# A recurrent stack of eight 3x3 convolutions in fp32: inner column products in split float32r form, attention sums in PSUM

### What does this kernel compute?

```python
for idx in range(L):
    x = jax.nn.relu(lax.conv_general_dilated(x, conv_w[idx], (1, 1), 'SAME', dimension_numbers=dn)
                    + conv_b[idx][None, :, None, None])
    seq = x.mean((-2, -1))
    nh, nc = _dsu(seq, ht[0], ct[0], p)
    ht, ct = (nh[None], nc[None])
    h_in, c_in = (ht[-1], ct[-1])
    if idx != 0:
        hx, cx = (h_in[0], c_in[0])
        kh, _ = _dsu(k, hx, cx, p)
        k = k * kh
        pooled = v.mean((-2, -1))
        vh, _ = _dsu(pooled, hx, cx, p)
        v = v * vh[..., None, None]
    x, k, v = _attention(x, k, v)     # x + sum over earlier layers of softmax weight * v
```

### Which lines change?

- The inner products are done in float32r: inner weights and `mid_terms` are each split into a rounded part (`hi`) and a remainder (`lo`), and each matmul becomes three (hi x hi, hi x lo, lo x hi). The outer products stay fp32.
- The hi part of the terms is written by ScalarE, the lo part by GpSimd, each one operation over 784 elements per convolution. The weights get one more rounding and one more subtraction per row of each layer.
- Attention sums: the first sum reads the image from SBUF and writes to a pair of PSUM banks (`blend_ps`), the next ones run in these banks, the last writes back to SBUF.
- The convolution has two pairs of PSUM banks in place of three.
- The two outer products follow each other directly on TensorE.
- Inner terms have 2 buffers in place of 4; layers 2 and 3 are prepared in later slots.

```diff
--- before.py
+++ after.py
@@ -23,8 +23,8 @@
 LANES = 5
 DEPTH = 4
 HEAD = {0: 0, 1: 1, 2: 2, 3: 1, 4: 1, 5: 3, 6: 3, 7: 4}
-PREPARED_IN = {0: 1, 2: 2, 5: 3, 7: 4, 10: 5, 11: 6, 12: 7}
-PAIR = [0, 1, 2, 0, 1, 2, 0, 1]
+PREPARED_IN = {0: 1, 2: 2, 7: 3, 8: 4, 10: 5, 11: 6, 12: 7}
+PAIR = [0, 1] * 4
 SINCE = [next(k for k in range(1, SLOTS + 1) if PAIR[p - k] == PAIR[p]) for p in range(SLOTS)]
 PREP_PAIR = 1
 
@@ -146,7 +146,7 @@
 
 
 def conv_seq_kernel(nc, x, conv_w, conv_b, ih_w1, ih_b1, ih_w2, ih_b2, hh_w1, hh_b1, hh_w2, hh_b2, out):
-    f32 = mybir.dt.float32
+    f32, f32r = mybir.dt.float32, mybir.dt.float32r
     ALU, ACT, AX = mybir.AluOpType, mybir.ActivationFunctionType, mybir.AxisListType
 
     with ExitStack() as ctx:
@@ -160,9 +160,13 @@
 
             return bass.AP(ap.tensor, ap.offset + shift if shift else ap.offset, [list(ap.ap[0])] + dims)
 
-        weight = [sb(f"weight{l}", [128, 3 * TERMS, 128]) for l in range(L)]
-
-        mid_terms = [sb(f"mid_terms{b}", [128, 2, PLANE]) for b in range(DEPTH)]
+        weight = [sb(f"weight{l}", [128, 6, 128]) for l in range(L)]
+        w_hi = [sb(f"w_hi{l}", [128, 6, 128], f32r) for l in range(L)]
+        w_lo = [sb(f"w_lo{l}", [128, 6, 128], f32r) for l in range(L)]
+
+        mid_terms = [sb(f"mid_terms{b}", [128, 2, PLANE]) for b in range(2)]
+        mid_hi = [sb(f"mid_hi{b}", [128, 2, PLANE], f32r) for b in range(2)]
+        mid_lo = [sb(f"mid_lo{b}", [128, 2, PLANE], f32r) for b in range(2)]
         end_terms = [sb(f"end_terms{b}", [128, 2, PLANE]) for b in range(DEPTH)]
         first_product = sb("first_product", [128, PLANE])
 
...
@@ -214,7 +219,8 @@
         h_wide = sb("h_wide", [128, JOINT])
         SEQ = 15
 
-        conv_ps = [ctx.enter_context(nc.psum_tensor(f"conv_ps{b}", [128, 2, 512], f32)) for b in range(3)]
+        conv_ps = [ctx.enter_context(nc.psum_tensor(f"conv_ps{b}", [128, 2, 512], f32)) for b in range(2)]
+        blend_ps = ctx.enter_context(nc.psum_tensor("blend_ps", [128, 2, 512], f32))
         side_ps = ctx.enter_context(nc.psum_tensor("side_ps", [128, 2, 512], f32))
         prep_ps = conv_ps[PREP_PAIR]
         score_ps = side_ps[:, 0, 0:L]
...
@@ -418,20 +428,26 @@
 
             def product(t, m, bank, fresh=False):
 
-                terms, l = (mid_terms if m < 2 else end_terms)[buffer(t)], t.layer
+                l, b = t.layer, two(t)
+                if m < 2:
+                    pairs = ((w_hi[l], mid_hi[b]), (w_hi[l], mid_lo[b]), (w_lo[l], mid_hi[b]))
+                else:
+                    pairs = ((weight[l], end_terms[buffer(t)]),)
                 for row in (1, 0, 2):
                     o0, o1 = max(0, 1 - row), H - max(0, row - 1)
-                    mm = nc.tensor.matmul(
-                        bank[:, o0 * HALF:o1 * HALF], weight[l][:, 3 * m + row, :],
-                        terms[:, m % 2, (o0 + row - 1) * HALF:(o1 + row - 1) * HALF],
-                        start=fresh and row == 1, stop=row == 2, skip_group_check=True)
+                    for k, (w, terms) in enumerate(pairs):
+                        mm = nc.tensor.matmul(
+                            bank[:, o0 * HALF:o1 * HALF], w[:, 3 * (m % 2) + row, :],
+                            terms[:, m % 2, (o0 + row - 1) * HALF:(o1 + row - 1) * HALF],
+                            start=fresh and row == 1 and k == 0, stop=row == 2 and k == len(pairs) - 1,
+                            skip_group_check=True)
                 return mm
 
             def begin(t):
                 if t.gate_image:
                     pe.wait_ge(w_ready, 3 * (t.layer + 1))
                 after(pe, relu_done, t.back(SINCE[t.place]))
-                pe.wait_ge(mid_formed, number(t) + 1)
+                pe.wait_ge(mid_ready, number(t) + 1)
                 product(t, 0, sum_bank(t), fresh=True).then_inc(first_done, 1)
 
             def middle_sum(t):
@@ -525,11 +541,9 @@
                     scores(prev2)
                 if prev is not None:
                     even_end(prev)
+                    odd_end(prev)
                 if own:
                     gate_second(*own[0])
-                if prev is not None:
-                    odd_end(prev)
-                if own:
                     hidden_state(prev2.layer + 1)
                 if len(own) > 1:
                     gate_first(*own[1])
@@ -538,14 +552,15 @@
                 if len(own) > 1:
                     gate_second(*own[1])
                     scores(prev2)
-                if prepared_in(slot) is not None:
-                    prepare(prepared_in(slot))
-                if prepared_in(slot) == L - 1:
-                    pe.wait_ge(w_gathered, 3 * L)
+                l = prepared_in(slot)
+                if l is not None:
+                    after(pe, relu_done, slot.back(2))
+                    prepare(l)
+                if l in (2, L - 1):
+                    pe.wait_ge(w_gathered, 3 * (l + 1))
                     open_diff_bank(PREP_PAIR)
 
             open_diff_bank(0)
-            open_diff_bank(2)
             pe.wait_ge(setup_copied, 4)
             pe.wait_ge(consts_set, 8)
             hidden_state(0)
@@ -561,9 +576,11 @@
                     if n >= 2:
                         act.wait_ge(w_ready, n - 1)
                     taps = prep_ps[:, n % 2, 0:384].rearrange("p (k o) -> p k o", k=3)
-                    nc.scalar.activation(weight[l][:, 6 + r, :], taps[:, 2, :], ACT.Copy)
-                    nc.scalar.activation(weight[l][:, 9 + r, :], taps[:, 0, :], ACT.Copy)
+                    nc.scalar.activation(weight[l][:, r, :], taps[:, 2, :], ACT.Copy)
+                    nc.scalar.activation(weight[l][:, 3 + r, :], taps[:, 0, :], ACT.Copy)
                     nc.scalar.activation(middle[:, n % 2, :], taps[:, 1, :], ACT.Copy).then_inc(w_gathered, 1)
+                    act.wait_ge(w_formed, n + 1)
+                    nc.scalar.activation(w_hi[l][:, r:6:3, :], halves[:, n % 2], ACT.Copy).then_inc(w_rounded, 1)
 
             def hidden_state(m):
                 act.wait_ge(hh_mm, m + 1)
@@ -624,6 +641,12 @@
                 act.wait_ge(max_ready, attending(t) + 1)
                 nc.scalar.activation(weights[:, b, 0:l], score_ps[:, 0:l], ACT.Exp, bias=neg_max[:, b, :],
                                      accum_out=weights[:, b, l:l + 1]).then_inc(exp_ready, 1)
+
+            def round_middle(t):
+                after(act, sum_done, t.back(2))
+                act.wait_ge(mid_formed, number(t) + 1)
+                nc.scalar.activation(mid_hi[two(t)][:, :, :], mid_terms[two(t)][:, :, :], ACT.Copy).then_inc(
+                    mid_rounded, 1)
 
             def form_edges(t):
                 after(act, conv_done, t.back(DEPTH))
@@ -664,6 +687,8 @@
                 attends = prev2 is not None and prev2.layer > 0
                 if joint:
                     joint_relu(slot)
+                if near is not None:
+                    round_middle(near)
                 if cur is not None:
                     copy_first(cur)
                 if joint:
@@ -688,6 +713,7 @@
                     prepare(prepared_in(slot))
 
             first = Task(None, 0, 0)
+            round_middle(first)
             form_edges(first)
             act.wait_ge(setup_transposed, 1)
             nc.scalar.activation(w1[:, :], side_ps[:, 0, 0:2 * R], ACT.Copy).then_inc(setup_copied, 1)
@@ -719,12 +745,15 @@
                     if n:
                         dve.wait_ge(w_ready, n)
                     dve.wait_ge(w_gathered, n + 1)
-                    nc.vector.tensor_tensor(outer, weight[l][:, 6 + r, :], weight[l][:, 9 + r, :], ALU.add)
+                    nc.vector.tensor_tensor(outer, weight[l][:, r, :], weight[l][:, 3 + r, :], ALU.add)
                     nc.vector.tensor_scalar(half_middle, middle[:, n % 2, :], 0.5, None, ALU.mult).then_inc(prep_link, 1)
                     dve.wait_ge(prep_link, n + 1)
-                    nc.vector.scalar_tensor_tensor(weight[l][:, r, :], outer, 0.5, half_middle, ALU.mult, ALU.add)
-                    nc.vector.scalar_tensor_tensor(weight[l][:, 3 + r, :], outer, 0.5, half_middle, ALU.mult,
-                                                   ALU.subtract).then_inc(w_ready, 1)
+                    nc.vector.scalar_tensor_tensor(halves[:, n % 2, 0], outer, 0.5, half_middle, ALU.mult, ALU.add)
+                    nc.vector.scalar_tensor_tensor(halves[:, n % 2, 1], outer, 0.5, half_middle, ALU.mult,
+                                                   ALU.subtract).then_inc(w_formed, 1)
+                    dve.wait_ge(w_rounded, n + 1)
+                    nc.vector.tensor_tensor(w_lo[l][:, r:6:3, :], halves[:, n % 2],
+                                            w_hi[l][:, r:6:3, :].bitcast(f32), ALU.subtract).then_inc(w_ready, 1)
 
             def seed(t):
                 n = number(t)
@@ -741,14 +770,13 @@
                 return rows[:, :, 0:W:2], rows[:, :, 1:W:2]
 
             def form_middle(t):
-                apart(dve, t)
```

(37 more changed lines are left out.)

### What did one profiled run look like?

One profiled execution on the slowest core, in us unless ns is written; L12 is line 12 of the kernel. 1 busy time (PEld: TensorE's weight loads), 2 busy tenths in 40 slices (PEclk: granted clock), 3 DMA queues, 4 the chain that ended last, 5 costly groups with the idle time before them and its releaser, 6 DMA issues.

```text
span 2353.6 us, 29124 instructions
## 1 busy us (share of the span) xinstructions
PE 2210.2 (94%) x7673; PEld 1324.8 (56%) x7673; DVE 1723.5 (73%) x3653; ACT 579.8 (25%) x1814; POOL 298.7 (13%) x845
## 2 busy tenths in 40 slices
PE   5689889999999999999999999999999999999875
PEld 3445455655555565655555565555555565555542
DVE  2234467878778778778778778788778778788765
ACT  2222222222222222222222222222222222222211
POOL 0011110111111111111011111111011111111101
PEclk8789899999999999999999999999999999999987
DMA  2000000000000000000000000000000000000000
GB/s 76 27 8 7 7 0 15 14 14 14 14 14 7 14 7 14 14 14 14 14 14 7 7 13 14 14 14 14 14 14 7 7 14 14 14 7 8 7 7 14
DMA packets 11417, 30.99 MB, mean 13 GB/s; under 512 B 2090, under 2 KB 2164, under 8 KB 11380
## 3 DMA queue, kind: packets, MB, share of 16 engines
q1 hardware_dynamic: 11380, 30.55, 3.8%
HBM read 17.70 MB, written 12.85 MB: 13 GB/s over the span
## 4 chain that ended last, share of the span: by engine, by line
PE 83%; issue 7%; DVE 4%; POOL 3%; ACT 2%; POOLq 0%; SPq 0%; ACTq 0%; DMA 0%; DVEq 0%
PE conv_ps L424 78%; PE side_ps L455 2%; PE side_ps L503 2%; DVE hist_all L810 1%; DVE x_out L810 1%; PE side_ps L495 1%; POOL factor L915 1%; POOL state L924 1%; POOL state L926 1%; ACT hist_all L657 1%; PE side_ps L480 1%; DVE conv_ps L733 0%; DVE products L783 0%; ACT end_terms L639 0%; ACT first_product L620 0%
## 5 line engine op out<-in xcount | busy, mean ns | idle before, releaser
L424 PE MATMUL conv_ps<-mid_terms,weight 128*128 128x378 f32 (+1 forms) x3072 | 1076.9, 497 | 21.6 <-DVE mid_terms L753 9.2
L424 PE MATMUL conv_ps<-end_terms,weight 128*128 128x378 f32 (+1 forms) x3072 | 1067.0, 497 | 26.9 <-DVE conv_ps L733 26.9
L424 PEld LDWEIGHTS conv_ps<-mid_terms,weight 128*128 128x128 f32 x3072 | 585.1, 193 | 423.0 <-issue 27.3
L424 PEld LDWEIGHTS conv_ps<-end_terms,weight 128*128 128x128 f32 x3072 | 573.4, 193 | 390.3 <-issue 51.4
L810 DVE SCALAR_TENSOR_TENSOR hist_all<-hist_all,factors (+1 forms) x672 | 698.1, 1039 | 61.2 <-DVE hist_all L810 32.8
L657 ACT ACTIVATE hist_all<-conv_ps,conv_bias 128x784 f32 (+1 forms) x224 | 204.6, 914 | 657.0 <-PE conv_ps L424 411.3
L733 DVE TENSOR_TENSOR conv_ps<-first_product,conv_ps 128x392 f32<-128x392 f32 x256 | 144.9, 566 | 182.4 <-PE conv_ps L424 182.3
L620 ACT ACTIVATE first_product<-conv_ps 128x392 f32<-128x392 f32 x256 | 127.3, 497 | 599.7 <-PE conv_ps L424 585.9
L904 POOL TENSOR_TENSOR taken<-joint_gates 128x56 f32<-128x56 f32 x68 | 48.8, 718 | 1627.6 <-ACT joint_gates L611 1627.6
L810 DVE SCALAR_TENSOR_TENSOR x_out<-hist_all,factors,x_out 128x784 f32<-128x784 f32 x224 | 231.7, 1034 | 5.8
L759 DVE TENSOR_TENSOR end_terms<-hist_all 128x728 f32 (+1 forms) x224 | 203.9, 910 | 5.5 <-issue 5.5
(11 more groups left out here) (81 smaller groups left out, 863.4 us busy)
## 6 DMA issues: line engine op xcount, KB each, us to landing
x_in<-in_x SPq DMA_DIRECT2D x32, 392.0 KB, 3.0
out<-x_out SPq DMA_DIRECT2D x32, 392.0 KB, 2.4
hist_all<-in_L_conv_conv_w SPq DMA_DIRECT2D x8, 576.0 KB, 3.9
hist_all<-in_L_conv_ih_w SPq DMA_DIRECT2D x1, 48.0 KB
hist_all<-in_L_conv_hh_w SPq DMA_DIRECT2D x1, 48.0 KB
hist_all<-in_L_conv_ih_w SPq DMA_DIRECT2D x1, 16.0 KB
hist_all<-in_L_conv_hh_w SPq DMA_DIRECT2D x1, 16.0 KB
w<-in_L_conv_ih_b SPq DMA_DIRECT2D x1, 1.5 KB
```

The costliest lines, as they stand in the source:

```text
L424: mm = nc.tensor.matmul(bank[:, o0 * HALF:o1 * HALF], weight[l][:, 3 * m + row, :], terms[:, m % 2, (o0 + row - 1) * HALF:(o1 + row - 1) * ...
```

### How fast was the old version?

| what | value |
|---|---|
| time, median of 3 | 2358.77 us (2357.74 to 2360.29) |
| the profiled execution: time, span | 2355.43 us, 2353.6 us |
| TensorE (PE) busy | 2210.2 us, 94% of the span |
| TensorE weight loads (PEld) busy | 1324.8 us, 56% |
| VectorE (DVE) busy | 1723.5 us, 73% |
| ScalarE (ACT) busy | 579.8 us, 25% |
| GpSimd (POOL) busy | 298.7 us, 13% |
| chain that ended last | PE 83%, of it `conv_ps` L424 78% |
| granted TensorE clock, mean | 0.966 of full speed |

### What happened to the run time?

The kernel now needs 2.2% more time.

The changed kernel takes 2409.61 us (median of 4, 2402.36 to 2412.15) against 2358.26 us before (median of 4). The ratio is 1.0215, 95% interval 1.0188 to 1.0241: about 51 us slower, where 2250 us had been forecast.

What follows compares the result with a forecast made beforehand. TensorE was taken to bound the kernel: 0.8 - 0.35 = 0.45 us saved per convolution, times 256 is 115 us, about 10 us back, so 2358.8 us becomes some 2250 us. The range was 2165 to 2335 us.

Steps and rivals of the forecast that it cites:

- the 0.35 us charged for all that takes back: Per convolution, one charge for VectorE's pace, GpSimd's subtraction, relu's bank deadline and preparation, set against TensorE's 0.8 us.
- The hold-up: On VectorE: the new GpSimd subtraction may delay operations with two SBUF inputs; no size of its own, inside 0.35 us.
- a slot ahead and off the path: Rounding and subtraction of the inner terms were placed one slot early, off the path; no separate size.
- TensorE's saving: Inner products: 18 float32r matmuls at 0.18 us, 3.2 us, replace about 4.0 us of fp32, saving 0.8 us per convolution.
- VectorE as the next pace: VectorE needs some 7.1 us per convolution against TensorE's new 7.5 us floor; with four sums it sets the pace.
- Two pairs of banks suffice in the middle: Relu must finish 1.3 us after the last outer product; nine short matmuls, 1.6 us, just cover it.
- The start and the end: Fill and drain save less, and weights take two more operations per row, 24 times: about 10 us back.
- The strongest other side: A float32r matmul takes both fp32 records: 2.0 us more per convolution, near 2870 us; slower by over 0.2% had 0.09.

### Why was the prediction wrong?

The forecast was 2250 us: TensorE saves 0.8 us in each of 256 convolutions, 0.35 us of it is lost again, and about 10 us are added at the start. Measured were 2409.6 us against 2358.3 us. In what follows, a rate is the time from one convolution to the next in the middle of the run, read from the traces.

**The main cause.** The new GpSimd subtraction (784 elements, 1.86 us, once per convolution) holds up VectorE's operations that read two operands from SBUF, and TensorE waits behind them. With this subtraction cut to 28 elements, and every instruction of VectorE, ScalarE and TensorE unchanged, the kernel took 2281.5 us instead of 2409.6 us. In the changed kernel VectorE's `end_terms` took 1187 ns and `products` 366 ns on average; with the short subtraction 911 and 167 ns, as before the change (910 and 163). Taken one by one, the operations of the changed kernel fall into two kinds. Of the 224 `products`, 28 started while a subtraction ran; they took 1.78 us on average and ended with it, and the other 196 took 0.16 us. Of the 224 `end_terms`, 100 started inside a subtraction and took 1.53 us, the others 0.91 us. The 28 are no accident: it is the same operation in each iteration of 8 slots, of four elements, since GpSimd writes the `state` that it waits for and starts the subtraction directly afterwards (in one case VectorE followed 0.06 us behind). The page "SBUF — State Buffer" of the Trainium skill (section "Who interferes with whom") states that a VectorE instruction with two SBUF inputs contends with a GpSimd instruction that reads SBUF, and that one with at most one SBUF input, outside the 2-port performance modes, does not. The runs agree on both sides: 88 attention sums within the PSUM banks started inside a subtraction and took 1.04 us like the others. (The first sum of each image has two SBUF inputs, but none of these started inside a subtraction.) With the split done alone, sums in SBUF, the sums took 1.22 and 1.47 us on average (2.46 and 2.65 us where they started inside a subtraction) and the kernel 2531.3 us.

**The step that failed: the 0.35 us charged for all that takes back.** It measured 0.67 us, more than the whole gain. The hold-up was named, as something that "may" occur, and no size was worked out for it. The forecast priced the subtraction as TensorE meets it itself, a slot ahead and off the path, and that part held: TensorE's wait for the subtraction's own result was 18.9 us in the whole run. The books of the middle of the run, in us per convolution:

| | us |
|---|---|
| before, TensorE busy all the time | 8.29 |
| TensorE's own rate after the change (subtraction and sums both cut) | 7.65 |
| with VectorE's full sums, subtraction still cut | 7.82 |
| the changed kernel | 8.32 |

The gain was 0.64 us; VectorE's own work takes back 0.17 us, and the subtraction 0.50 us. (The second and third rows come from kernels that leave out part of the result; the second was timed once.) On VectorE the subtraction costs 0.42 us per convolution in longer operations: (277 ns x 224 + 203 ns x 224) / 256. On TensorE this turns up as pauses, since the scores stand ahead of the outer products in TensorE's order and need `products`: TensorE's wait there was 130.8 us in the changed kernel, 67.4 us with the subtraction cut and 43.6 us before. Between 600 and 2000 us TensorE's pauses of over 0.3 us make 87.1 us in the changed kernel and 28.4 us with the subtraction cut, a difference of 0.36 us per convolution. The rest is the clock: 10 of the 21 pauses of 2.5 us were followed by a stretch at the lower level, 34.1 us in all, that is 0.10 us per convolution if half of it is lost. Together that is 0.46 of the 0.50 us.

**TensorE's saving was right in kind and too large.** The forecast was 0.8 us, measured were 0.64 us. The float32r matmul, which no row had shown, was sized well: 0.18 us forecast, 0.17 to 0.18 us measured from start to start. Most of the rest lies in what it replaces: the forecast took 0.335 us for an fp32 record, 4.02 us until the last of 12 had ended, while the starts of the inner records lie 0.320 us apart in the kernel before (median from 600 to 2000 us). 12 x 0.320 less 18 x 0.175 is 0.69 us. Where the last 0.05 us goes is open.

**VectorE as the next pace was right, but its work is not a simple sum.** Halving the attention sums, with the full subtraction, took 1.4 us of VectorE work from each convolution and gave only 0.28 us; `end_terms` then grew to 1403 ns, as 122 of them, and no longer 100, started inside a subtraction. When VectorE meets the subtraction depends on its own timing.

**Two pairs of banks suffice in the middle, as forecast.** With everything changed but the split, the rate was 8.28 us per convolution (8.29 before). The kernel still took 2375.7 us, 0.9% more than before, all of it in the fill and the drain.

**The start and the end were mis-sized.** Some 10 us were forecast; the ninth convolution came 36 us later than before, and the last 23 cost 11 us more. At the ninth convolution the parts of the change add up: 9.7 us without the split, 26.3 us with the split alone. (They do not later: at the 41st the delays are 22.6, 30.8 and, with both, 37.2 us.) Of the 26.3 us most is the preparation of the weights. Without the rounding and subtraction of the 24 weight rows the ninth convolution came 22 us earlier and the kernel took 2390.9 us, 13 to 19 us less. The forecast's 10 us are 0.42 us for each of the 24 rows, but each of the two operations alone takes that long (0.42 and 0.43 us), and a row must pass both before the next row starts: 24 x 0.84 is 20 us. TensorE also does less in the fill and runs at a lower clock there: from 120 to 240 us it was busy 80.4 us at a granted clock of 0.76, before the change 103.1 us at 0.89, without those steps 90.3 us at 0.82. With the middle nearly a draw (6 us lost from the 9th to the 233rd convolution), the two ends are most of the measured 51 us. What makes up the 11 us of the drain is open.

**The strongest other side was not what happened.** It was a float32r matmul as dear as an fp32 one, with 2870 us. Its matmuls leave one record each, 0.17 to 0.18 us apart. The real counterweight was an engine that the page showed as 13% busy.

### What carries over to other kernels?

An elementwise operation that is moved to an idle GpSimd is not free if VectorE reads two SBUF operands at the same time. A first estimate of its price is its length times the share of the span that VectorE spends on operations of that kind. In the kernel before these are `mid_terms`, `end_terms`, `products` and `factors`, 611 us of 2354 us, so 0.26 x 1.86 us is 0.48 us per convolution; 0.42 us were measured. Remember that a four-element operation on the critical path can wait as long as a large one, and look at what GpSimd starts right behind a result that VectorE waits for: here another place for the subtraction in GpSimd's order might spare the 28 collisions, which no run tested.

Keep one operand of VectorE's long operations in PSUM if such a GpSimd operation is needed. With the sums in SBUF the split kernel took 2531.3 us, with the sums in PSUM 2409.6 us; these two differ in banks and order too, but without the split the same differences made the kernel 0.9% slower, not faster. And when the pace of TensorE is cut, ask which small wait in its instruction order will turn into a pause, and what the fill pays for added preparation steps.

### What did the runs show of the hardware?

- A float32r matmul of 128x128 against 378 or 392 columns: one record, 0.17 to 0.18 us from start to start, with weight loads of 0.19 us beside it. An fp32 one: two records, 0.64 to 0.66 us together from start to start.
- GpSimd's subtraction of two fp32 operands of 784 elements takes 1.86 us on average, and of 28 elements 0.26 us.
- The hold-up works both ways. A VectorE operation with two SBUF inputs that starts inside the subtraction lasts until its end or longer (`products` 1.78 us for 0.16 us). When such an operation is already running, it keeps its length, and the subtraction takes up to 2.30 us in the changed kernel and 2.70 us with the split alone (1.85 us otherwise).
- VectorE's sum with an operand in PSUM is as fast as one with both in SBUF (1038 and 1039 ns), and is not slowed by GpSimd's subtraction (1036 ns for the 88 that started inside one).
- The clock fell to 0.50 for 3.3 us, starting 1.7 us after a pause of 2.5 us in which TensorE had done nothing, though TensorE was busy without a break when it fell. Of 21 pauses of this length 10 were followed by such a fall. With the subtraction cut no pause ahead of the scores was over 1 us between 600 and 2000 us, and the clock stayed at 1.00 there.
